# Local attention: the shift of the values on GpSimd as a full copy with its own signal and a copy of the lower half, without drains

## The edit

`shifted` first copies all 128 partitions one block on and signals, waits on its own semaphore for that copy, and then overwrites the first 64 partitions with the unshifted values and signals again. Both drains go. `b_mix` waits for two signals for each unit instead of one.

```diff
             def shifted(u):
                 pool.wait_ge(vB_in, u + 1)
                 if u >= 2:
                     pool.wait_ge(ax_out, 2 * (u - 1))
-                pool.tensor_copy(vS[0:W, u % 2], vB[0:W, u % 2])
-                pool.drain()
-                pool.tensor_copy(vS[W:P, u % 2, 1:BLK], vB[W:P, u % 2, 0:BLK - 1]).then_inc(vS_in, 1)
-                pool.drain()
+                pool.tensor_copy(vS[:, u % 2, 1:BLK], vB[:, u % 2, 0:BLK - 1]).then_inc(vS_in, 1)
+                pool.wait_ge(vS_in, 2 * u + 1)
+                pool.tensor_copy(vS[0:W, u % 2], vB[0:W, u % 2]).then_inc(vS_in, 1)
...
             def b_mix(u):
                 pe.wait_ge(pT_in, 2 * (u + 1))
-                pe.wait_ge(vS_in, u + 1)
+                pe.wait_ge(vS_in, 2 * (u + 1))
```

## The computation

```python
nw = n // W                                      # n = 512, W = 64
win = lambda t: t.reshape(b, HEADS, nw, W, DIM_HEAD)
def look_around(t):
    prev = jnp.pad(t[:, :, :-1], ((0, 0), (0, 0), (1, 0), (0, 0), (0, 0)))
    return jnp.concatenate([prev, t], axis=3)
bq = win(q)
bk = look_around(win(k))
bv = look_around(win(v))
...
sim = jnp.einsum('bhnqd,bhnkd->bhnqk', bq, bk) * DIM_HEAD ** (-0.5)
sim = jnp.where(allow[None, None], sim, NEG)
attn = jax.nn.softmax(sim, axis=-1)
out = jnp.einsum('bhnqk,bhnkd->bhnqd', attn, bv)
```

## The kernel as it stood

| what | before |
|---|---|
| time, median of 3 runs (lowest to highest) | 720.38 us (719.35 to 721.27) |
| the profiled execution: its time, its span | 722.49 us, 720.7 us |
| granted TensorE clock, mean | 0.985 |
| TensorE (PE) busy | 679.5 us, 94% |
| VectorE (DVE) busy | 483.0 us, 67% |
| ScalarE (ACT) busy | 406.1 us, 56% |
| GpSimd (POOL) busy | 261.6 us, 36% |

### Its profile

How to read it: one execution, slowest core, us unless ns; L and a number is a source line. 1 busy time by engine, 2 the same in 40 slices (tenths; PEclk the granted TensorE clock), 3 DMA queues, 4 the chain that set the end, 5 groups by cost and what they waited for, 6 DMA issues and landing times.

```text
span 720.7 us, 16732 instructions
## 1 busy us (share of the span) xinstructions
PE 679.5 (94%) x5786; PEld 550.1 (76%) x5792; DVE 483.0 (67%) x1105; ACT 406.1 (56%) x1488; POOL 261.6 (36%) x382
## 2 busy tenths in 40 slices
PE   4899999999999989999999999899899999999795
PEld 3687888887887757787877877788688788788674
DVE  6533333338988678887787878547778777877672
ACT  3354444442221457777677677758666666756761
POOL 2130000000000479776777767214545344333110
PEclk9999999999999989999999999999899999999999
DMA  8802000000000232333333333212656555545432
GB/s 254 323 1 65 1 0 0 0 0 0 0 0 1 60 89 61 99 81 88 80 96 85 87 90 93 54 38 89 192 169 195 156 167 169 164 138 168 132 110 66
DMA packets 66619, 65.98 MB, mean 92 GB/s; under 512 B 12369, under 2 KB 52401, under 8 KB 65905
## 3 DMA queue, kind: packets, MB, share of 16 engines
q1 hardware_dynamic: 60320, 45.90, 23.2%
q0 software_dynamic: 6224, 19.14, 7.5%
HBM read 29.50 MB, written 18.61 MB: 67 GB/s over the span
## 4 chain that ended last, share of the span: by engine, by line
PE 80%; DVE 8%; ACT 4%; issue 3%; POOL 1%; DVEq 1%; SPq 1%; DMA 1%; ACTq 0%; POOLq 0%
PE ps L833 10%; PE ps L845 9%; PE ps L1160 7%; PE ps L894 7%; PE ps L1135 5%; PE ps L1094 5%; PE ps L1144 5%; PE ps L1017 4%; PE ps L820 4%; PE ps L814 4%; PE ps L965 4%; PE ps L1003 3%; PE ps L991 3%; PE ps L1030 3%; ACT stage L1388 2%
## 5 line engine op out<-in xcount | busy, mean ns | idle before, releaser
L1388 ACT ACTIVATE stage<-ps,nmB 128x128 f32<-128x128 f32 x256 | 91.6, 387 | 49.5 <-DVE nmB L1779 49.5
L1456 ACT ACTIVATE early<-ps,nmC 128x128 f32<-128x128 f32 (+1 forms) x224 | 77.7, 360 | 57.6 <-DVE nmC L1854 56.6
L641 POOL TENSOR_TENSOR early<-stage 128x512 f32<-128x512 f32 x64 | 88.6, 1406 | 54.5 <-DVE stage L1747 44.5
L845 PE MATMUL ps<-stage 128*128 128x128 f32 (+2 forms) x448 | 86.1, 321 | 1.4 <-DVE stage L1640 1.2
L833 PE MATMUL ps<-stage,early 128*128 128x128 f32 (+2 forms) x448 | 87.1, 323 | 0.0
L833 PEld LDWEIGHTS ps<-stage,early 128*128 128x128 f32 x448 | 66.0, 194 | 24.5 <-issue 15.5
L845 PEld LDWEIGHTS ps<-stage 128*128 128x128 f32 x448 | 65.5, 191 | 12.1 <-issue 1.9
L1635 DVE COPY stage<-ps 128x512 f32<-128x512 f32 x32 | 22.1, 692 | 70.6 <-PE ps L820 70.2
L1333 ACT ACTIVATE stage<-ps 128x512 f32<-128x512 f32 x64 | 31.4, 491 | 65.2 <-PE ps L833 65.2
L603 POOL COPY gscr<-early 128x128 f32 (+1 forms) x8 | 2.4, 294 | 167.9 <-PE ps L814 167.9
L894 PE MATMUL ps<-early 128*128 128x512 f32 x128 | 62.3, 610 | 0.3 <-DVE sT L1699 0.3
(11 more groups left out here) (216 smaller groups left out, 1476.4 us busy)
## 6 DMA issues: line engine op xcount, KB each, us to landing
early<-early SPq DMA_DIRECT2D x256, 64.0 KB, 2.0
early<-prows SPq DMA_DIRECT2D x128, 64.0 KB
prows<-stage POOLq DMA_DIRECT2D x24, 256.0 KB, 2.6
prows<-early POOLq DMA_DIRECT2D x24, 256.0 KB, 2.7
cos<-prows SPq DMA_DIRECT2D x64, 64.0 KB
krows<-stage POOLq DMA_DIRECT2D x8, 320.0 KB, 2.7
stage<-krows SPq DMA_DIRECT2D x32, 80.0 KB, 2.3
x<-in_x SPq DMA_DIRECT2D x4, 256.0 KB, 3.6
```

Of the source, the lines that this page charges most:

```text
L641: pool.tensor_tensor(to, a, b, (ALU.subtract, ALU.add)[f]).then_inc(rot_in, 1)
L845: t = pe.matmul(ps[:, b, q0:q1], vN[:, b % 2, m, :], simA[:, b % 2, s, at:at + q1 - q0], start=False, stop=False, skip_group_check=True)
L1388: t = act.activation(pB[:, u % 2, at, :], ps[:, 4 + h, i * P:(i + 1) * P], ACT.Exp, bias=nmB[:, u % 2, at:at + 1], accum_out=rsB[:, u % 2, ...
L1456: act.activation(pC[:, n % 2, hg, 0:m], ps[:, 5 + k, hg * P:hg * P + m], ACT.Exp, bias=nmC[:, k, hg:hg + 1], accum_out=rsC[:, k, hg:hg + 1])
```

## Measured

| what | before | after |
|---|---|---|
| time, median | 720.75 us (719.35 to 721.27) | 769.06 us (768.37 to 770.90) |
| the profiled execution: its time, its span | 722.49 us, 720.7 us | 768.37 us, 766.6 us |
| granted TensorE clock, mean | 0.985 | 0.965 |
| TensorE busy; span less busy | 679.5; 41.2 us | 696.3; 70.3 us |
| VectorE busy | 483.0 us | 521.6 us |

The account below looks back on a forecast made before the run. TensorE was taken to bound local attention, with GpSimd's loop nearly as long. Savings of 1.3 + 0.7 = 2.0 us gave 718.4 us from 720.4, range 716.0 to 720.9 us.

Parts of the forecast that it names:

- fifteen rounds would save 1.3 us: Local attention: fifteen pairs of heads at 6.95 us each return to 6.86 us, saving 1.3 us.
- The mixing has grown from 1.08 to 1.15 us: Local attention, mixing of the values: said to take 1.15 us instead of 1.08 in the fifteen pairs at 6.95 us.
- The drain between the copies waits for the gather's remainder: GpSimd's shift: the drain waits for the gather, a semaphore wait doesn't; GpSimd's loop shortens by 1 to 1.5 us.
- The rest of what GpSimd saves becomes idle time: GpSimd in local attention: its further saving gains no time, since TensorE is the next limit 0.1 us lower.
- The drain at the end was counted as a gap of 0.31 us to be saved: Before the query and key additions: they start some 0.3 us sooner, perhaps giving 0.5 to 1 us in the first pairs.
- The strongest way to the other side: Local attention: GpSimd's earlier work stretches VectorE's normalisations, 0.1 us in each of 25 pairs, 722.9 us; chance of slower 0.07.

## Afterwards

### Why the prediction was wrong

The prediction was 718.4 us, and 769.06 us was measured, against 720.75 us before.

The main cause: with the drain at the end of the shift gone, GpSimd runs its second copy and the two additions without a break, 3.05 us on end, all reading SBUF. VectorE's normalisation of the probabilities, which takes both inputs from SBUF, started within this stretch's copy in 14 rounds and took 3.1 to 3.6 us instead of 0.69, and TensorE waited for its result. With that one drain put back the kernel took 720.30 us (ratio to before 0.9983, 0.9959 to 1.0006). With a wait on GpSimd's own signal in its place it took 716.69 us.

Point by point:

- **GpSimd's loop was nearly as long as TensorE's, the shift ended TensorE's wait in some rounds, and fifteen rounds would save 1.3 us.** Borne out for these rounds. With neither drain and a wait on GpSimd's own signal behind each copy, they take 6.82 us each where they had averaged 6.95: 102.3 us instead of 104.3. That isn't the whole of local attention, which took 216.3 us in that kernel's profiled execution against 216.9 before. The medians are 4.2 us apart (716.69 against 720.85 us); where the rest of this lies the traces don't show. With only the drain between the copies replaced, the time was that of before within its interval (720.30 us), so a gain from this drain alone is neither shown nor excluded.
- **The mixing has grown from 1.08 to 1.15 us.** A misreading that cost nothing in the sum. From the start of its first matmul to the end of its last, each of the 32 mixings takes 1.15 us. The chain counts 1.08 where TensorE's work before overlaps the start by 0.07 (286.53 on the chain, 286.46 in the timeline), and 1.15 where TensorE had waited.
- **The drain between the copies waits for the gather's remainder, a wait on the semaphore does not.** The traces agree. In the kernel before the gap is 0.13 us without a gather and 1.07 to 2.39 us directly behind one. In the changed kernel it is 0.06 us in every round, and with that drain put back and none at the end, gaps of 0.22 to 1.75 us returned in rounds with a gather.
- **"The rest of what GpSimd saves becomes idle time, since TensorE is the next limit 0.1 us lower."** This is the step that failed. GpSimd's idle time ahead of its first copies did grow, from 22.5 us in all to 111.5 us; part of that comes from the longer rounds, since with a wait in place of the drain at the end it is 50.1 us. But GpSimd now starts its copies when the values arrive, about 0.6 us ahead of a normalisation, and without the drain it doesn't step aside. The earlier work of an engine with time to spare became the wait of one without.
- **The drain at the end was counted as a gap of 0.31 us to be saved, worth 0.5 to 1 us in the first rounds.** The same step, seen from the other side: the gap was what let VectorE in behind the copy. Even 0.08 us does so. The gain in the first rounds doesn't show in the traces kept: the first eight took 55.1 us before and 57.1 us with a wait in place of that drain, in one execution of each.
- **The strongest way to the other side was named, and far too small.** It was GpSimd's work stretching the normalisations, at 0.1 us in each of 25 rounds, or 722.9 us. The mechanism was the right one; measured were about 2.9 us in nearly all of 14 rounds. The size was taken as a slight slowing of two operations side by side, and it is a full wait for what GpSimd has lined up. The trace of before had such a case: a normalisation of 1.43 us that began in the second of two additions and ended 0.55 us after it.

Of the 45.9 us by which the profiled span grew, 29.1 us are idle time of TensorE and 16.8 us slower work. The clock has a part in this: after the waits the trace shows a granted clock of 0.79 over 8.2 us, with projections at 2.65 us instead of 1.72. With one more wait of GpSimd between its additions the long normalisations took 2.34 us, TensorE kept its clock (0.992) and its busy time (680.0 us), and the kernel took 747.36 us, nearly all of the loss by idle time.

When the normalisation falls into the stretch matters too. With a drain between the copies and none at the end, the stretch was still there, yet one normalisation alone took 3.58 us, most others came outside the second copy, and the kernel took 725.82 us.

The Trainium skill's page "SBUF — State Buffer", section "Who interferes with whom", says that a VectorE instruction with two SBUF inputs contends with a GpSimd instruction that reads SBUF and not with one that only writes it. The runs agree in both halves: beside reading instructions the normalisations took up to 3.58 us, and with fills, which only write, in place of the additions they took at most 1.12 us, held up by the copy ahead of the fills alone. VectorE's rotations, with one input from PSUM, never took more than 693 ns.

### What to carry to other kernels

Before a drain or a wait of GpSimd is taken out, look at what VectorE runs beside it: an operation with both inputs in SBUF can have to wait for the whole run of reading GpSimd instructions that it meets, here up to three, and the gap that looks like waste may be what ends that run. Keep long runs of GpSimd broken up by a wait on its own signal, which here left gaps of 0.06 to 0.09 us where the drain between the copies left about 1.4 us behind a gather. And when an engine off the critical path becomes faster, ask where in the round its work will now lie, and which operation of the critical engines lies there already.

### What the runs showed of the hardware that had not been expected

- A normalisation that starts in GpSimd's second copy was let in, in all 14 cases of the changed kernel, neither when that copy ended nor between the two additions, only after the last: 3.56 us in all where it began at 350.74, ending 0.56 us after it. The Trainium skill's page "SBUF — State Buffer", section "SBUF: two separate sides", says that whoever starts first gets the shared ports for the whole instruction; here the hold went over three instructions where no wait stood between them, and the measurement decides.
- A wait on a semaphore that is met almost at once, with a gap of 0.06 to 0.09 us, ends the hold. Where in the run the operation starts decides over 2.7 us: in the changed kernel a normalisation that began at 325.82, within the first copy, took 0.90 us, and one that began at 350.74, within the second, took 3.56 us.
- The hold doesn't always go over to the next instruction. In the kernel before, where a drain stands ahead of the additions, 12 normalisations that began within the first addition were let in behind it: one that began at 350.25 took only 0.79 us, and so was through before the second had ended (352.17). A thirteenth, begun 0.03 us before the first addition's end, waited for the second too (1.81 us). In the changed kernel, where the copy stands directly ahead, two that began within the first addition waited for the second as well and took 2.00 us. And with a drain between the copies and none at the end, one of the two normalisations that began within the second copy was let in behind it (1.10 us) and the other only behind the additions (3.58 us). What decides this is open.
